# Cross-attention stage: value weight folded into the film weights, keys made before the loop, power tables without copies, statistics moved; second attention: maxima of two chunks turned together

## The edit

Wv is turned, multiplied into both film weights before the loop (`fold_film`), and the loop multiplies the attention with the turned context instead of the values. The film biases become one more row of the film weights, met by a row of ones in `ctT`. The keys of batches 2 to 7 are made before the loop. The power tables are written in place, ScalarE places the blocks of `gr` and `gi`, and the statistics of later batches stand behind the last ranking round. In the second attention the maxima of two chunks share one tile, each chunk picks its rows by a mask, and the load of the expert weights waits for the gathers of the first two batches.

```diff
+        bias = sb("biases", [UNIT + 1, 4 * D])
+        down_bias = sb("down_bias", [PARTS, D])
...
+            load(bias[UNIT:UNIT + 1, 2 * D * n:2 * D * (n + 1)], row(self.dram["L0_xattn_" + name]))
+        load(down_bias[:], spread("b2", PARTS))
...
+            "s4_fields_a_keys", [[HD]] * 11, [[B - 2, S]])
...
+        v = [sb(f"a_v{n}", [P, ST, 2 * CP]) for n in range(2)] + [v2]
...
-                    pool.wait_ge(late, 16 * N_LATE)
+                    pool.wait_ge(folded, 4)
...
+                        do.mark(pool.tensor_tensor(film[n][:], film[n][:], gate[:, 0:1].unsqueeze(1)
+                                                   .to_broadcast([P, DC, 2 * D]), ALU.mult))
+                    do.wait()
+                    unit = slice(UNIT, UNIT + 1)
+                    for n, at, add in ((0, 0, g_in), (0, D, b_in)):
+                        here = film[n][unit, 0, at:at + D]
+                        pool.tensor_tensor(here, here, add[unit], ALU.add).then_inc(film_set, 1)
+                    here = film[1][unit, 0, 0:D]
+                    pool.tensor_scalar(here, here, 1.0, None, ALU.add).then_inc(film_set, 1)
...
-                def bias_sums():
-
-                    pool.wait_ge(loaded, 16 * N_LOADS)
-                    do(pool.tensor_tensor(bias[:, 0:4 * D], bias[:, 0:4 * D], gate[0:PARTS, 0:1]
-                                          .to_broadcast([PARTS, 4 * D]), ALU.mult))
-                    for n in range(2):
-                        s = bias[:, 2 * D * n:2 * D * n + D]
-                        do.mark(pool.tensor_scalar(s, s, 1.0, None, ALU.add))
-                    do.wait()
-                    s_in, h_in, t = bias[:, 0:D], bias[:, D:2 * D], film_t[0:PARTS, 0]
-                    do(pool.tensor_tensor(t, s_in, b_in[0:PARTS], ALU.mult))
-                    do.mark(pool.tensor_tensor(s_in, s_in, g_in[0:PARTS], ALU.mult))
-                    do(pool.tensor_tensor(h_in, h_in, t, ALU.add))
-                    pool.tensor_copy(bias[:, 0:1], bias[:, 0:1]).then_inc(bias_rest, 1)
...
+                for t, one in ((zr, 1.0), (wr, 1.0), (zi, 0.0), (wi, 0.0)):
+                    pool.memset(t[:, 0, :], one).then_inc(g_blank, 1)
...
-                bias_sums()
+                pool.wait_ge(loaded, 16 * N_LOADS)
...
+                def values_turned():
+
+                    act.wait_ge(turned_ps, 1)
+                    act.activation(wvT[:], pC[:, :, 0:2 * CP], ACT.Copy).then_inc(turned_sb, 1)
+
+                def film_folded():
+
+                    for n in range(2):
+                        act.wait_ge(folded_ps, n + 1)
+                        act.activation(film[n][0:CP], pW[0:CP, 2 * n:2 * n + 2].rearrange(
+                            "p c k s -> p c (k s)"), ACT.Copy).then_inc(folded, 1)
+                        unit = slice(UNIT, UNIT + 1)
+                        act.activation(film[n][unit, 0, :], bias[unit, 2 * D * n:2 * D * (n + 1)],
+                                       ACT.Copy).then_inc(folded, 1)
+
+                def keys_out(n):
+
+                    reached(act, keys_ps, n)
+                    act.activation(keys[:, 2 * n:2 * n + 2, :], (pC, pH)[n % 2][:], ACT.Copy
+                                   ).then_inc(keys_sb.s, 1)
...
+                    act.activation(v[f % SLOTS][:], pB[:, :, 0:2 * CP], ACT.Copy).then_inc(v_sb.s, 1)
...
+                    own = slice(0, 2 if f < 2 else 1)
+                    act.activation(qk[:, own], pB[:, own], ACT.Copy).then_inc(proj_sb.s, 1)
...
+                def blocks(n):
+
+                    act.wait_ge(g_blank, 6)
+                    act.wait_ge(g_made, n + 1)
+                    for h in range(2):
+                        q = slice(64 * h, 64 * h + 64)
+                        act.activation((gr, gi)[n][q, h], part[0][q, n * NCP:(n + 1) * NCP, :],
+                                       ACT.Copy).then_inc(g_set, 1)
...
+                values_turned()
+                blocks(0)
+                blocks(1)
+                film_folded()
                 act.wait_ge(core.loads[0], 16)
                 x_normal(1)
                 values_out(1)
                 projected(1)
+                for n in range(B // 2 - 1):
+                    keys_out(n)
...
+                for t in range(ST):
+                    act.activation(ctT[UNIT:UNIT + 1, 0, t * P:(t + 1) * P],
+                                   core.ones_bf[UNIT:UNIT + 1, :], ACT.Copy)
...
-                    if ST <= i + 3 < B:
-                        x_stats(i + 3)
-                    if 0 <= i - 3 < NEXT - 1:
-                        next_stats(i - 3)
                     if has(b):
                         for r in (1, 2):
                             eight(b, r)
...
                                           .to_broadcast([P, R, TOPK]), ALU.subtract
                                           ).then_inc(ranked.s, 1)
                         take(3, range(HALF))
+                    if ST <= i + 3 < B:
+                        x_stats(i + 3)
+                    if 0 <= i - 3 < NEXT - 1:
+                        next_stats(i - 3)
+                    if has(b):
                         shares_of(b)
                         take(3, range(HALF, R), taken)
...
-                    t0, t1 = (t[:, 0:NCP, :] for t in part)
                     cr, nci = (t[:].unsqueeze(1).to_broadcast(wide) for t in (dcr, dci))
-                    for out, a, b, op in ((gr, cr, nci, ALU.add), (gi, nci, cr, ALU.subtract)):
+                    for n, (a, b, op) in enumerate(((cr, nci, ALU.add), (nci, cr, ALU.subtract))):
+                        t0, t1 = (t[:, n * NCP:(n + 1) * NCP, :] for t in part)
                         do.mark(dve.tensor_tensor(t0, zr[:], a, ALU.mult))
                         do.mark(dve.tensor_tensor(t1, zi[:], b, ALU.mult))
                         do.wait()
-                        for h in range(2):
-                            q = slice(64 * h, 64 * h + 64)
-                            do.mark(dve.tensor_tensor(out[q, h], t0[q], t1[q], op))
-                        do.wait()
-
-                for t in (zr, wr):
-                    do(dve.memset(t[:, 0, :], 1.0))
-                for t in (zi, wi):
-                    do(dve.memset(t[:, 0, :], 0.0))
-                do(dve.tensor_copy(cosb, zr[:, 1, :]))
-                do(dve.tensor_copy(sinb, zi[:, 1, :]))
-                z8 = powers(zr, zi, NCP, (cosb, sinb))
-                do(dve.tensor_copy(cosb, z8[0]))
-                do(dve.tensor_copy(sinb, z8[1]))
+                        dve.tensor_tensor(t0, t0, t1, op).then_inc(g_made, 1)
+
+                dve.wait_ge(g_blank, 4)
+                powers(zr, zi, NCP, after=(wr[:, 1, :], wi[:, 1, :]))
                 dve.wait_ge(core.loads[0], 16)
                 x_stats(1)
-                dve.wait_ge(g_blank, 2)
                 products()
-
-                r8, i8, cur = powers(wr, wi, NA // 4, (cosb, sinb))
+                dve.wait_ge(g_made, 2)
+                dve.wait_ge(g_set, 2)
+
+                r8, i8, cur = powers(wr, wi, NA // 4)
                 r16, i16 = sq[cur][:, 0, :], sq[cur][:, 1, :]
                 csquare(r16, i16, r8, i8, sh, sq_)
+                dve.wait_ge(g_set, 4)
                 for n in range(2):
                     d = slice(n * HD // 2, (n + 1) * HD // 2)
                     extend(wr, wi, NA // 4, r8, i8, d)
-                    extend(wr, wi, NA // 2, r16, i16, d)
-                    dve.tensor_copy(sh, sq_).then_inc(tables, 1)
+                    extend(wr, wi, NA // 2, r16, i16, d, lambda ins: ins.then_inc(tables, 1))
+                    dve.wait_ge(tables, n + 1)
 
...
-                        last = pe.matmul(pB[:, g, :], core.ctxT[:, c, at:at + P], wv[:, c, :],
+                        last = pe.transpose(pB[:, g, c * CP:(c + 1) * CP],
+                                            core.ctxT[:, c, at:at + P], core.ident[0:CP, 0:CP])
+                    return last
+
+                def fold_film():
+
+                    for k in range(DC):
+                        for c in range(2):
+                            last = pe.transpose(pC[:, k, c * CP:(c + 1) * CP],
+                                                wv[:, c, k * P:(k + 1) * P], core.ident[0:CP, 0:CP])
+                    last.then_inc(turned_ps, 1)
+                    pe.wait_ge(late, 16 * N_LATE)
+                    pe.wait_ge(turned_sb, 1)
+                    reached(pe, score_sb, 0)
+                    for n in range(2):
+                        for c in range(2):
+                            for k in range(DC):
+                                last = pe.matmul(flat(pW[0:CP, 2 * n + c]),
+                                                 wvT[:, k, c * CP:(c + 1) * CP], film[n][:, k, :],
+                                                 start=(k == 0), stop=(k == DC - 1))
+                        last.then_inc(folded_ps, 1)
+
+                def keys_of(n):
+
+                    if n:
```

(140 more changed lines are left out.)

21 lines of the change are left out of this document (7 added, 14 removed).

## What the kernel has to compute

```python
scores = einsum('bthd,bghd->bhtg', x_text @ Wq, x_vision @ Wk) / sqrt(DH)
topv, topi = top_k(where(vision_mask, scores, -inf), 32)
attn = zeros_like(scores).at[..., topi].set(softmax(topv))
c_t = einsum('btg,bgd->btd', attn.mean(heads), x_vision @ Wv) * text_mask
x = layernorm(x_text, g_norm_in, b_norm_in)
scale_in, shift_in = split(c_t @ W_film_in + b_film_in, 2)
x = x * (1.0 + mod_gate * scale_in) + mod_gate * shift_in
y = s4d(x, log_dt, A_re, A_im, C_re, C_im, D_skip)   # convolution with K, by a DFT
scale_out, shift_out = split(c_t @ W_film_out + b_film_out, 2)
y = y * (1.0 + mod_gate * scale_out) + mod_gate * shift_out
xt = x_text + y
xt = xt + gelu(layernorm(xt, g_ffn, b_ffn) @ W1 + b1) @ W2 + b2
x = x + layernorm(xt, g_norm_out, b_norm_out)
...                                                  # hard-routed leaf networks
x = x + softmax(q @ k.T / sqrt(16)) @ v @ wo + bo    # second attention, with biases
...                                                  # mixture of experts
```

## The kernel as it stood

| what | number |
|---|---|
| time, median of 3 runs | 1389.23 us (1388.48 to 1389.38) |
| the profiled execution | 1390.84 us, span 1389.1 us |
| mean granted TensorE clock | 0.928 |
| busy: TensorE, VectorE, ScalarE, GpSimd | 1184.2, 888.3, 581.6, 475.9 us |
| granted clock in 0 to 35, 35 to 70, 70 to 90, 90 to 110, 110 to 130 us | 1.00, 0.64, 0.50, 0.50, 0.83 |
| sum of the two head halves (L790), once a turn, eight times | 1.2 us each, from 118.0 to 386.5 us: 38.4 us a turn |
| block products (L994), 64 x 1024 elements, four times | 1227 ns each, from 43.96 to 51.4 us |
| TensorE idle before the kernel products (L1116), until the first half of the tables (L1018) | 18.1 us, they start at 75.6 us |
| VectorE waiting for ScalarE's exponents (L775), in 190 to 340 us | 3.1 us in 3 turns |
| turning of maxima (L3144), 128 x 128 | 64 instructions, 273 ns |

### Profiler output for the unedited kernel

One profiled execution on the slowest core, in us unless ns is written; L12 is line 12 of the kernel. 1 busy time (PEld: TensorE's weight loads), 2 busy tenths in 40 slices (PEclk: granted clock), 3 DMA queues, 4 the chain that ended last, 5 costly groups with the idle time before them and its releaser, 6 DMA issues. The chain is left out here.

```text
span 1389.1 us, 24618 instructions
## 1 busy us (share of the span) xinstructions
PE 1184.2 (85%) x7104; PEld 863.1 (62%) x7108; DVE 888.3 (64%) x2537; ACT 581.6 (42%) x1106; POOL 475.9 (34%) x753
## 2 busy tenths in 40 slices
PE   1388799999986588899988949579999899999997
PEld 1286577777765477577767737456666555555564
DVE  7998989999932466656564647456676425353534
ACT  2115455666541224467753327246666521211120
POOL 2247344455555108837427247322120000000000
PEclk9658999999998899999998969779999999999999
DMA  9000000000000373496738417711010000000000
GB/s 274 22 2 1 1 1 1 1 1 1 1 1 1 80 251 99 145 294 218 244 97 274 150 50 108 201 29 17 9 17 1 1 0 1 15 0 15 0 16 15
DMA packets 92614, 92.25 MB, mean 66 GB/s; under 512 B 27080, under 2 KB 77770, under 8 KB 92492
## 3 DMA queue, kind: packets, MB, share of 16 engines
q1 hardware_dynamic: 80204, 65.59, 15.4%
q0 software_dynamic: 12288, 25.18, 7.2%
HBM read 76.05 MB, written 14.68 MB: 65 GB/s over the span
## 5 line engine op out<-in xcount | busy, mean ns | idle before, releaser
L3448 ACT ACTIVATE m_silu<-m_psG 128x512 f32<-128x512 f32 x48 | 28.7, 597 | 215.2 <-PE m_psU L3568 215.2
L3501 DVE TENSOR_TENSOR m_act<-m_silu,m_psU 128x512 f32<-128x512 f32 x48 | 33.0, 688 | 122.6 <-ACT m_silu L3448 107.3
L2212 PE MATMUL gq_psH<-gq_xT,gq_w 128*128 (+1 forms) x564 | 97.6, 297 | 5.3 <-ACT gq_w L1922 3.4
L2212 PEld LDWEIGHTS gq_psH<-gq_xT,gq_w 128*128 128x128 f32 x564 | 76.5, 195 | 31.8 <-issue 27.3
L2222 PE MATMUL gq_psY<-leaf_w,gq_hT 128*128 (+1 forms) x282 | 88.4, 396 | 6.0 <-DVE gq_hT L2098 5.9
L3568 PE MATMUL m_psG<-m_xnT,m_gate 128*128 128x512 f32 x192 | 91.5, 599 | 2.1 <-PEq L192 2.1
L3568 PE MATMUL m_psU<-m_xnT,m_up 128*128 128x512 f32 x192 | 91.2, 598 | 0.0
L2098 DVE SCALAR_TENSOR_TENSOR gq_hT<-gq_xT,unit_leaf,gq_act 128x128 f32<-128x128 f32 x141 | 49.7, 353 | 47.8 <-ACT gq_act L1930 26.5
L205 POOL TENSOR_SCALAR m_rstd<-m_mean_var 128x4 f32<-128x4 f32 x4 | 0.9, 233 | 231.5 <-DVE m_mean_var L1297 231.5
L1814 POOL DMA_INDIRECT gq_x<-rows_x,gq_token_i x48 | 46.1, 961 | 89.3 <-DVE gq_tile_row L2091 54.6
L765 DVE MATCH_REPLACE8 s_product_a_rest<-a_top,s_product_a_rest 128x256 f32<-128x256 f32 x192 | 76.1, 409 | 0.3 <-issue 0.3
(11 more groups left out here) (564 smaller groups left out, 3060.1 us busy)
## 6 DMA issues: line engine op xcount, KB each, us to landing
leaf_w<-in_group_w SPq DMA_DIRECT2D x128, 128.0 KB, 4.0
leaf_w<-in_group_w SPq DMA_DIRECT2D x64, 256.0 KB, 4.7
a_w<-in_L_xattn_W SPq DMA_DIRECT2D x2, 1024.0 KB, 12.7
rows_x<-token_rows SPq DMA_DIRECT2D x8, 256.0 KB, 5.0
sorted_y_q<-gq_y SPq DMA_DIRECT2D x16, 128.0 KB, 4.8
sorted_y_k<-rows_ahead SPq DMA_DIRECT2D x16, 128.0 KB, 5.4
sorted_y_v<-gq_y SPq DMA_DIRECT2D x16, 128.0 KB, 1.7
rows_f<-token_rows SPq DMA_DIRECT2D x8, 256.0 KB, 2.7
```

Source lines behind the costliest of these rows:

```text
L2212: last = pe.matmul(psH[n % 2][:, 0:P], w1[n % 3][:, c, :], xT[:, c, bass.ds(g * -P + u * P, P)], start=(c == 0), stop=(c == DC - 1))
```

## On the chip

Change in run time: +4.0%.

The change made the kernel slower. It takes 1446.4 us (median of 8 runs, 1443.05 to 1447.7) against 1389.32 us in the same comparison: a ratio of 1.0405, with a 95% interval of 1.0392 to 1.0417, about 57 us more. The profiled execution of the changed kernel has a span of 1447.4 us and a mean granted clock of 0.908 (0.928 before).

A forecast was written before the change was run, and what follows sets the result against it. The prediction took VectorE to replace TensorE as the limit of a first-stage turn, near 36.2 us. Its terms, 15 (loop) + 4 (ahead of it) + 5 (maxima) + 4 (gather) = 28 us, gave 1361 us, range 1347 to 1375 us.

The forecast's parts named there:

- moving the statistics: First-stage loop: VectorE's statistics only move to where it waited about 1 us for ScalarE's exponents; no cost counted.
- strongest way to a slower time: Folding and keys delay kernel products over 15 us, new VectorE waits eat the rest: near 1395 us; chance of slower 0.03.
- a new wait each turn: First-stage loop: VectorE, now without slack, meets a new wait each turn that eats the remaining gain; no separate size.
- The limit of a turn: First-stage loop: VectorE becomes the limit near 36.2 us instead of 38.4, saving 2.2 us a turn, 15 us for seven.
- 4.4 us of a turn's work off TensorE: First-stage loop: cheaper value products, keys made before the loop and dropped film biases save TensorE about 4.4 us each turn.
- Ahead of the loop: Before the loop: fewer VectorE table instructions save 5 us; folding and keys may use up 18.1 us idle; 4 us counted.
- The second attention: Second attention: 5 us from fewer transposes of maxima plus 4 us from expert weights loading behind the first two gathers.
- the gather's 4 us: Second attention: expert weights load behind the first two gathers, saving 4 of the 9.5 us TensorE waits there.
- The 5 us for turning half as many maxima: Second attention, TensorE busy 48.1 of 50 us: 32 of 64 transposes of maxima go, less split-shift costs, saving 5 us.

## Review

### Why the prediction was wrong

The prediction was 1361 us, 28 us faster, with a range of 1347 to 1375 us; measured were 1446.4 us, 57 us slower, outside the range and on the other side.

**The failed step: moving the statistics was taken as free.** The statistics are those of a later batch's tokens, 0.74 us of work on VectorE, which the change moved behind the last ranking round. The prediction said that they "only move to where it waited about 1 us". It looked at the engine that does this work, and not at who waits for the result. GpSimd takes its instructions in program order, and in each turn it had the factors of these statistics ahead of the complex products of the turn. Counted from VectorE's first instruction of a turn, the statistics began after 12.1 us before (194.6 to 206.8 us) and after 28.8 us in the change (213.1 to 241.9 us), and GpSimd's products with the spectrum, which stand behind them, began after 35.1 us (248.2 us) instead of 21.7 (216.3 us). A turn became one chain through three engines: ranking and statistics on VectorE, 3 us of factors and 12 us of products on GpSimd, 6.3 us of inverse DFT on TensorE, then the next ranking. The turn read in the trace took 51.4 us instead of 38.4, and there were five such turns. This is the main cause, and three runs show it. With the statistics moved alone, on the kernel before, the time rose by 66 us (ratio 1.0468, 1.044 to 1.0497). With them put back in the changed kernel it fell from 1446.4 to 1378.9 us. With them left late, but GpSimd's factors placed behind its products, it was 1375.5 us. The page Perfetto Trace Analysis of the Trainium skill (section Tensor Engine Instruction) calls VectorE, ScalarE and GpSimd strict first in, first out; the trace agrees: ScalarE had the spectrum for GpSimd's products out at 183.8 us, but GpSimd began them only at 196.0 us, behind the wait for the statistics and the factors.

The prediction named as its strongest way to a slower time a delay of the kernel products and "a new wait each turn", and gave it 0.03. The second half of that was what happened, but it put the new wait down to no instruction, and followed no dependence to find it. The trace before held the hint: GpSimd already waited up to 7.7 us for these very statistics, in their early place.

**The limit of a turn: the engine right, the gain too large.** The prediction took 4.4 us of a turn's work off TensorE, but its own terms give 4.0 (2.1 less 0.5 for the value products, 1.0 for the keys, 0.6, 0.4 and 0.4 for the biases); the time does not hang on it, since VectorE was to be the limit either way. It took VectorE as the next limit, at 36.2 us a turn instead of 38.4, and counted 15 us for seven turns. With the statistics in their old place VectorE did become the limit, busy 38.1 of 40 us, but at 37.3 us a turn: 1.1 us a turn, 7 us in all. Its work was as counted, about 35.5 us a turn. But the estimate let its idle time fall from about 2.9 to 0.7 us, for which it gave no reason; about 1.8 us stayed, part of it the wait for ScalarE's scaled exponents (2.2 us in 150 us), which the change does not touch.

**Ahead of the loop: right, a little small.** Four block products on VectorE became two and the copies went, and the first sum of the head halves came 5.3 us earlier, where 4 us were counted. The folding and the keys filled TensorE's idle time but did not delay the kernel products. These started at 70.1 us instead of 75.6, and TensorE had still waited 4.2 us for VectorE's tables:

```profile
70.11 0.28 PE L1174 MATMUL a_psW<-s_tables_a_work 128*32 128x16 f32 x2 [4.22 <-DVE s_tables_a_work L930]
```

**The second attention: half of it wrong.** Of the 9 us counted, the gather's 4 us came when these edits were run alone (3.8 us less waiting, and the whole kernel 3.5 us faster, 1.5 to 5.6). The 5 us for turning half as many maxima did not come at all. A TensorE that is busy 48.1 of 50 us was read as the limit; the trace shows that the distance between ScalarE's exponents is set by a ring through one PSUM tile, 5.8 and 6.2 us with and without the change. In the changed kernel the gather's part came too: from the first gather's issue to the first statistics it took 5.7 us instead of 9.5, and TensorE's wait fell from 9.5 to 5.7 us. But the time from the first product behind the first stage to that issue grew from 423.5 to 427.5 us and hid it. The change edits nothing there. The same stretch took 423.0 us with the second attention's edits alone, 427.7 us with the statistics put back and 423.4 us with GpSimd's factors moved, so it comes 4 us longer or shorter with edits that do not touch it; why stays open.

So with the statistics back in their old place the sum is 5 us ahead of the loop and 7 us in it, and 11.4 us were measured (ratio 0.9924, 0.9897 to 0.9952), against 28 predicted.

### What to carry to other kernels

When an instruction is to be moved, list who waits for its result and what stands behind that wait on the waiting engine; 0.74 us of work moved behind a long block cost 66 us. Where a consumer must wait for something late, put its wait behind the work that others need, as moving one call on GpSimd did here. And an engine that is busy 96% of a stage is not yet its limit: look for a repeated distance between two instructions of another engine that the change leaves the same.

### What the runs showed of the hardware

VectorE and GpSimd held each other up when their wide instructions on SBUF fell together. In the changed kernel's long turns GpSimd's products meet VectorE's weighting of the attention and its sum of the head halves. GpSimd's product of 128 x 512 took 1.27 us alone and 2.27, 2.24 and 2.24 us beside VectorE's 128 x 1024 instructions, which took 1.83 and 2.17 us instead of 1.23; the first of VectorE's, which began 0.08 us ahead of GpSimd's first, kept its 1.23 us.

```profile
197.51 1.83 DVE L822 SCALAR_TENSOR_TENSOR s_product_a_prob<-s_product_a_rest,s_product_a_prob 128x1024 f32<-128x1024 f32 x1 [0.37 <-ACT s_product_a_prob L636]
198.22 2.24 POOL L509 TENSOR_TENSOR s_tables_a_work<-s_tables_a_work,kernel_im 128x512 f32<-128x512 f32 x1
```

The kernel before had such meetings too, with a smaller instruction: VectorE's 128 x 256 subtraction ahead of the exponents took 1.32 us beside GpSimd's product there, and 0.42 us in the changed kernel, where GpSimd was idle. The page SBUF — State Buffer of the Trainium skill (section SBUF: two separate sides) says that this pair of engines shares ports by an exclusive lock, which goes for the whole instruction to the one that starts first, when VectorE has two SBUF inputs and GpSimd reads SBUF; the trace agrees, with 0.6 to 1.0 us added to each instruction that had to wait.

The idle time also cost clock. Behind 10.9 us without a matmul the inverse DFT ran at the lower clock: these windows of the changed kernel (length; busy us of TensorE, its weight loads, VectorE, ScalarE, GpSimd; granted clock) show 0.50 of full speed, the 1.2 GHz level, in 200 to 209 us and full speed again from 213 us.

```profile
200.00:206.00 6.00, 0.00 (x0) 0.00 (x0) 1.54 (x1) 0.00 (x0) 5.92 (x5) 0.50 0.00 0
206.00:209.00 3.00, 2.26 (x5) 1.85 (x6) 0.00 (x0) 0.00 (x0) 0.62 (x2) 0.50 0.00 0
209.00:213.00 4.00, 4.00 (x14) 3.24 (x12) 0.00 (x0) 0.00 (x0) 0.00 (x0) 0.62 0.00 0
213.00:218.00 5.00, 4.11 (x29) 3.21 (x27) 4.49 (x13) 1.43 (x3) 1.86 (x5) 1.00 0.00 0
```

The 16 inverse DFT instructions took 6.31 us there and 3.7 us in a full turn before: about 2.6 us more, in the middle of the chain.
